# A four-layer graph network: fills moved to ScalarE's queue in shorter packets, crossing rows fetched during the first propagation step, queries and keys stored head by head

### Which function is being tuned?

```python
def L0(X, rows, cols):                       # attention over edges, NH = 8, DH = 16
    h = X @ W_in + b_in
    q = (h @ Wq + bq).reshape(N, DH, NH) * DH ** (-0.5)
    k = (h @ Wk + bk).reshape(N, DH, NH)
    v = (h @ Wv + bv).reshape(N, DH, NH)
    score = einsum('edh,edh->eh', q[rows], k[cols])
    p = exp(score - segment_max(score, rows)[rows])
    attn = p / segment_sum(p, rows)[rows]
    return segment_sum(attn[:, None, :] * v[cols], rows).reshape(N, H)

def L1(x, edge_index, edge_vals):            # ten propagation steps
    def body(_, h):
        return (1.0 - ALPHA) * segment_sum(edge_vals[:, None] * h[col], row) + ALPHA * x
    return fori_loop(0, 10, body, x)
```

### What does the change do?

Five things change together. Fills write packets of 3.2 KB (four parts of each row) in place of 12.8 KB, and the 20 fills of the attention stage are issued by ScalarE with four in flight, one a slot from slot -3; the break rows come in three parts. The scatters of the attention stage start at half the rate up to slot 18 and then run on an even schedule, and a group is known to have landed three groups later, not four. `Wq`, `bq`, `Wk` and `bk` are permuted on the host so that each head's 16 features lie side by side; the score reduction reads them so. In the first propagation step rows are loaded in four column parts, 96 of the 104 crossing rows are fetched before the last scatters have landed, and the remaining 8 after. The fold runs before the tail block instead of after it, its evacuations come after all additions, and two kept row blocks are reloaded without waiting for the step's end.

```diff
-        LOADS = (15 + S) * 16
+        LOADS = (16 + S) * 16
...
-            fill_unit(sp, d, c, 0)
-            fill_unit(sp, d, c, 1)
+            fill_unit(sp, d, c, 0, 2)
+            fill_unit(sp, d, c, 1, 2)
...
-def fill_unit(sp, d, c, n):
...
-    if n >= 2:
-        sp.wait_ge(c.fill_done[n % 2], 16 * (n // 2))
-        sp.sem_inc(c.filled, 1)
-    if n == 0:
-        sp.dma_start(d.A[NC * NC:TRASH].rearrange("(p r) -> p r", p=NG), c.zeros[0:NG, :]).then_inc(c.fill_done[0], 16)
-    else:
-        rows = d.A[(n - 1) * (P * NC):n * (P * NC)].rearrange("(p r) -> p r", p=P)
-        sp.dma_start(rows, c.zeros[:]).then_inc(c.fill_done[n % 2], 16)
+FILL_RING, FILL_PARTS = 4, 4
+
+
+def fill_unit(engine, d, c, n, in_flight):
+
+    if n >= in_flight:
+        before = n - in_flight
+        engine.wait_ge(c.fill_done[before % FILL_RING], 16 * (before // FILL_RING + 1))
+    first, size = (NC * NC, NG) if n == 0 else ((n - 1) * (P * NC), P)
+    rows = d.A[first:first + size * NC].rearrange("(k p r) -> p k r", k=FILL_PARTS, p=size)
+    engine.dma_start(rows, c.zeros[0:size, :].rearrange("p (k r) -> p k r", k=FILL_PARTS)).then_inc(
+        c.fill_done[n % FILL_RING], 16)
+
+
+def wait_filled(engine, c, units):
+
+    for n in range(units - FILL_RING, units):
+        engine.wait_ge(c.fill_done[n % FILL_RING], 16 * (n // FILL_RING + 1))
...
 def scattered_by(slot):
...
-    late = FILLS - FIRST_FILLS + 1
+    if slot < 1:
+        return 0
+    late = FILLS - FIRST_FILLS - 2
     if slot <= late:
-        return 2 * ((slot + RING - 1) // RING)
-    begun = 2 * ((late + RING - 1) // RING)
+        return 2 * ((slot + 2 * RING - 1) // RING)
+    begun = 2 * ((late + 2 * RING - 1) // RING)
     return begun + (2 * BESIDE_GATHERS - begun) * (slot - late) // (NG - 1 - late)
 
+LAG = 3
+EARLY = 96
...
-    if half == 0:
-        if g >= RING:
-            pool.wait_ge(c.scattered[b], g // RING * (G * 16))
-            pool.sem_inc(c.landed, 1)
+    if half == 0 and g >= LAG:
+        land(pool, c, g - LAG)
...
-                    if scatter and FIRST_FILLS + turn * RING + b < FILLS:
-                        fill_unit(sp, d, c, FIRST_FILLS + turn * RING + b)
...
+                if scatter and isinstance(turn, int) and FIRST_FILLS + AHEAD + turn * RING + b < FILLS:
+                    fill_unit(act, d, c, FIRST_FILLS + AHEAD + turn * RING + b, FILL_RING)
...
-                nc.vector.tensor_reduce(score[b % 2][:, :, 0:H], prod[:].rearrange("p t (d h) -> p t h d", h=H), AX,
+                nc.vector.tensor_reduce(score[b % 2][:, :, 0:H], prod[:].rearrange("p t (h d) -> p t h d", h=H), AX,
                                         ALU.add).then_inc(scored, 1)
...
-        extra, whole = ring[0][0:NG, :], ring[1][0:NG, :]
+        extra, whole = kept[2][0:NG, :], kept[KEEP - 1][0:NG, :]
+        FIRST_KEEP = KEEP - 1
+        PARTS = 4
...
+            def load_parts(target, k, done):
+                for part in range(PARTS):
+                    own = slice(part * (NC // PARTS), (part + 1) * (NC // PARTS))
+                    sp.dma_start(target[:, own], A[k][:, own]).then_inc(done, 16)
...
+                if k == TAIL - 3:
+                    sp.wait_ge(c.landed, EARLY)
+                    sp.wait_ge(one_used, 1)
+                    load_extra(0, EARLY)
             sp.wait_ge(c.landed, NG)
-            sp.wait_ge(used[0], turns + 1)
-            sp.dma_start(extra, d.A[NC * NC:TRASH].rearrange("(p r) -> p r", p=NG)).then_inc(extra_in, 16)
+            load_extra(EARLY, NG)
+            load_tail()
...
             for g in scatters:
+                if g == EARLY + LAG + 1:
+                    gather_whole(0, EARLY, c.halves)
...
-            tail_block(0)
-            pe.wait_ge(extra_in, 16)
+            pe.wait_ge(h_ready, len(quads))
+            pe.wait_ge(extra_in, 32)
             pe.wait_ge(h_crossed, 16)
             for n, ((a, z), (b, e)) in enumerate(zip(chunks, pieces)):
                 if n:
                     pe.wait_ge(added, n)
                 nc.tensor.matmul(p_fold[0:NG, 0:e - b], c.same_row[:], extra[:, b:e], start=True,
                                  stop=True).then_inc(folded, 1)
-                nc.tensor.matmul(p_chunk[n], h_cross[:], extra[:, a:z], start=False, stop=True).then_inc(block_done, 1)
+                nc.tensor.matmul(p_chunk[n], h_cross[:], extra[:, a:z], start=False, stop=False)
+            tail_block(0)
...
+    def by_head(v):
+        return v.reshape(v.shape[:-1] + (D // 8, 8)).swapaxes(-1, -2).reshape(v.shape)
```

More of the change, by code:

```diff
@@ L112, in begin @@
         cross_f = s.sb("cross_f", [NG, 1])
+        late_cross = s.sb("late_cross", [NG - EARLY, 1], I32)
+        late_f = s.sb("late_f", [NG - EARLY, 1])
         cross_row = s.sb("cross_row", [NG, NG], I32)
@@ L159, in _ @@
             sp.dma_start(cross_row[:], bc(d.crossing, 0, NG)).then_inc(loaded, 16)
+            sp.dma_start(late_cross[:], d.crossing[EARLY:NG].rearrange("(p o) -> p o", o=1)).then_inc(loaded, 16)
             sp.dma_start(group_bases[:], d.group_bases).then_inc(loaded, 16)
@@ L174, in _ @@
                 if q + 2 < FIRST_FILLS:
-                    fill_unit(sp, d, c, q + 2)
+                    fill_unit(sp, d, c, q + 2, 2)
             sp.wait_ge(loaded, LOADS + 16)
@@ L312, in _ @@
                   nc.vector.tensor_copy(first_base[:], by_slot[:, 0:1]),
-                  nc.vector.tensor_copy(cross_f[:], c.crossing[:]))
+                  nc.vector.tensor_copy(cross_f[:], c.crossing[:]),
+                  nc.vector.tensor_copy(late_f[:], late_cross[:]))
             out(3)
@@ L317, in _ @@
                   nc.vector.tensor_scalar(c.halves[:, 0:1], cross_f[:], 2.0, None, ALU.mult),
-                  nc.vector.tensor_scalar(c.halves[:, 1:2], cross_f[:], 2.0, 1.0, ALU.mult, ALU.add))
+                  nc.vector.tensor_scalar(c.halves[:, 1:2], cross_f[:], 2.0, 1.0, ALU.mult, ALU.add),
+                  *[nc.vector.tensor_scalar(c.late_halves[:, k:k + 1], late_f[:], 2.0, float(k), ALU.mult, ALU.add)
+                    for k in range(2)])
             flat = [tile[:].rearrange("r i s -> r (i s)") for tile in (c.starts_at, c.ends_at, c.unlike)]
@@ L755, in _, with pipeline @@
             dve.wait_ge(applied, QUADS)
-def pipeline(engine, slot, ahead, behind=0):
+def pipeline(engine, slot, ahead, behind=0, first=1):
     assert behind <= RING
-    first = 1
     last = (NG - ahead) // RING
@@ L792, in scattered_by, with land @@
 def scattered_by(slot):
-    late = FILLS - FIRST_FILLS + 1
+    if slot < 1:
+        return 0
+    late = FILLS - FIRST_FILLS - 2
     if slot <= late:
-        return 2 * ((slot + RING - 1) // RING)
-    begun = 2 * ((late + RING - 1) // RING)
+        return 2 * ((slot + 2 * RING - 1) // RING)
+    begun = 2 * ((late + 2 * RING - 1) // RING)
     return begun + (2 * BESIDE_GATHERS - begun) * (slot - late) // (NG - 1 - late)
+LAG = 3
+EARLY = 96
+def land(pool, c, g):
+    pool.wait_ge(c.scattered[g % RING], (g // RING + 1) * (G * 16))
+    pool.sem_inc(c.landed, 1)
 def scatter_half(pool, d, c, g, half):
     b = g % RING
-    if half == 0:
-        if g >= RING:
-            pool.wait_ge(c.scattered[b], g // RING * (G * 16))
-            pool.sem_inc(c.landed, 1)
+    if half == 0 and g >= LAG:
+        land(pool, c, g - LAG)
     for t in (2 * half, 2 * half + 1):
@@ L881, in stream_softmax @@
         gathered = [s.sem(f"gathered{b}") for b in ring]
-        brk_in = [s.sem(f"brk_in{k}") for k in two]
+        brk_in = [s.sem(f"brk_in{k}") for k in range(3)]
         (passed, began, gapped, awayed, picked, flipped, evacuated, expanded, multiplied, scored, turned, ran, topped,
@@ L889, in stream_softmax @@
         joined, asked, given, chained, fetched = (s.sem(n) for n in ("joined", "asked", "given", "chained", "fetched"))
-        EARLY = 8
+        BREAKS = [0, 8, 40, T]
+        AHEAD = 3
         STARTS = 3 + (2 if dots else 0) + (2 if scatter else 0)
@@ L920, in _, with load_breaks @@
             base_regs = [sp.alloc_register(f"{name}_base{t}") for t in streams]
-            def load_breaks(part, a, z):
+            def load_breaks(part):
+                a, z = BREAKS[part] * P + (1 if part else 0), BREAKS[part + 1] * P + 1
                 for t in streams:
@@ L924, in load_breaks @@
                         brk_in[part], 16)
-            load_breaks(0, 0, EARLY * P + 1)
-            unrolled = -(-(FILLS - FIRST_FILLS) // RING) if scatter else 1
-            for turn in range(unrolled):
+            load_breaks(0)
+            for turn in range(3):
                 for b in ring:
                     load(turn, b)
-                    if turn * RING + b == 2:
-                        load_breaks(1, EARLY * P + 1, T * P + 1)
-                    if scatter and FIRST_FILLS + turn * RING + b < FILLS:
-                        fill_unit(sp, d, c, FIRST_FILLS + turn * RING + b)
[L935 to L939, removed]
+                    if (turn, b) in ((0, 3), (2, 0)):
```

(103 more changed lines are left out.)

### What did one profiled run look like?

How to read it: one execution, slowest core, us unless ns; L and a number is a source line. 1 busy time by engine, 2 the same in 40 slices (tenths; PEclk the granted TensorE clock), 3 DMA queues, 4 the chain that set the end, 5 groups by cost and what they waited for, 6 DMA issues and landing times. The chain is left out here.

```text
span 3771.7 us, 65126 instructions
## 1 busy us (share of the span) xinstructions
PE 3108.8 (82%) x17339; PEld 2161.4 (57%) x17339; DVE 1989.5 (53%) x6084; ACT 1128.0 (30%) x3628; POOL 1716.4 (46%) x1715
## 2 busy tenths in 40 slices
PE   5577777777759699999999999986677765989997
PEld 3466666666545255555555555544555553988887
DVE  5789999999930000000000000027999986777776
ACT  2333333333310000000000000027888864333332
POOL 3457777777667200000000000016777754777774
PEclk8666666666679799999999999997888777999999
DMA  8964444343228585575575567544333322555553
GB/s 301 359 205 117 118 114 120 113 121 114 77 105 296 180 288 197 212 273 183 198 284 202 196 228 259 184 164 105 76 77 77 77 56 97 135 137 138 139 138 101
DMA packets 279319, 618.44 MB, mean 164 GB/s; under 512 B 111517, under 2 KB 196307, under 8 KB 250880
## 3 DMA queue, kind: packets, MB, share of 16 engines
q1 hardware_dynamic: 195920, 448.75, 34.7%
q0 software_dynamic: 80480, 166.61, 16.6%
q10 hardware_dynamic: 2848, 2.29, 0.2%
HBM read 557.59 MB, written 59.88 MB: 164 GB/s over the span
## 5 line engine op out<-in xcount | busy, mean ns | idle before, releaser
L1496 PE MATMUL prop_p_h<-prop_ring,all_acc 128*128 128x448 f32 (+1 forms) x2520 | 954.8, 539 | 12.2 <-DMA prop_ring<-scratch_A 12.2
L1496 PEld LDWEIGHTS prop_p_h<-prop_ring,all_acc 128*128 128x128 f32 x2520 | 476.9, 190 | 471.2 <-issue 458.2
L1545 DVE SCALAR_TENSOR_TENSOR all_acc<-prop_p_h,all_acc 128x448 f32<-128x448 f32 (+1 forms) x70 | 43.5, 621 | 1167.9 <-PE prop_p_h L1496 1163.0
L378 POOL COPY fin_w_row<-all_ident 128x128 f32<-128x128 f32 x1 | 0.3, 287 | 1212.9 <-POOLq L66 1212.9
L1709 PE MATMUL tp_p_sum<-tp_pick,tp_msg 128*128 128x128 f32 x4160 | 491.5, 278 | 70.2 <-DVE tp_msg L1664 70.1
L954 POOL DMA_INDIRECT attn_gat<-scratch_kv_rows,all_index x416 | 413.9, 995 | 254.5 <-issue 168.3
L1709 PEld LDWEIGHTS tp_p_sum<-tp_pick,tp_msg 128*128 128x128 f32 x4160 | 474.1, 193 | 88.0 <-issue 75.4
L1613 POOL DMA_INDIRECT tp_gat<-scratch_tp_rows,all_index x416 | 420.6, 1011 | 143.5 <-issue 104.5
L814 POOL DMA_INDIRECT scratch_A<-matrix_add,matrix_to x416 | 407.3, 979 | 154.2 <-issue 116.4
L954 POOL DMA_INDIRECT gat_gat<-scratch_xw_rows,all_index x416 | 406.6, 977 | 147.3 <-issue 127.3
L1575 ACT COPY all_acc<-prop_p_t 128x512 f32<-128x512 f32 (+1 forms) x70 | 37.8, 540 | 1358.8 <-PE prop_p_t L1472 1358.8
(11 more groups left out here) (251 smaller groups left out, 4897.6 us busy)
## 6 DMA issues: line engine op xcount, KB each, us to landing
prop_ring<-scratch_A SPq DMA_DIRECT2D x180, 1600.0 KB, 7.9
scratch_A<-fill_zeros SPq DMA_DIRECT2D x25, 1600.0 KB
attn_win<-scratch_q_rows SPq DMA_DIRECT2D x416, 64.0 KB
attn_key_row<-scratch_key SPq DMA_DIRECT2D x104, 256.0 KB
prop_kept<-scratch_A SPq DMA_DIRECT2D x8, 1600.0 KB, 16.9
attn_gat<-scratch_kv_rows,all_index POOLq DMA_INDIRECT x416
scratch_A<-matrix_add,matrix_to POOLq DMA_INDIRECT x416
gat_gat<-scratch_xw_rows,all_index POOLq DMA_INDIRECT x416
```

The costliest lines, as they stand in the source:

```text
L1496: last = nc.tensor.matmul(p_chunk[n], h[:, k, :], rows[:, a:z], start=k == 0, stop=ends)
L1545: nc.vector.scalar_tensor_tensor(ht[:, a:z], p_chunk[n], 1.0 - ALPHA, x01[:, a:z], ALU.mult, ALU.add).then_inc(evacuated, 1)
```

### What were the times without the change?

| What | Before |
| --- | --- |
| time, median of three | 3774.66 us |
| the profiled execution, its own time | 3773.53 us |
| its span in the trace | 3771.7 us |
| TensorE busy | 3108.8 us (82%) |
| VectorE busy | 1989.5 us (53%) |
| GpSimd busy | 1716.4 us (46%) |
| ScalarE busy | 1128.0 us (30%) |
| mean granted TensorE clock, share of full | 0.851 |
| last instruction of the attention stage on VectorE | 1047.5 us |
| first row-block matmul of step 1, of step 2 | 1116.80 us, 1305.03 us |

### Faster or slower?

The edit saved 0.74% of the run time.

| What | Before | After |
| --- | --- | --- |
| time, median of four | 3774.55 us | 3745.11 us |
| ratio to before, 95% interval | | 0.9926 (0.9914 to 0.9939) |
| the profiled execution, its own time; its span | 3773.53; 3771.7 us | 3747.05; 3745.3 us |
| VectorE busy; GpSimd busy | 1989.5; 1716.4 us | 1949.8; 1716.9 us |
| step from slot 2 to slot 3 of the attention stage | 24.05 us | 10.09 us |

The kernel is 0.74% faster. The spans differ by 26.4 us. By slot 3 (a slot is timed by the start of its score reduction) the new kernel is 14.4 us ahead, by slot 103 it is 18.1 us ahead, and the first propagation step adds 8.2 us.

The account below looks back on a forecast made before the run. The prediction took VectorE (92.79 of 100 us busy) and GpSimd's indirect DMA issues to be full at once in the attention stage; 3774.7 - 21 - 15 = 3738 us, range 3708 to 3764.

Parts of the forecast that it names:

- 21 us from the attention stage: Attention stage: 12 us from ending most of one long early gather wait, plus 9 us from 18 early slots.
- 15 us from the first propagation step: First propagation step: fetching most crossing rows early saves about 17 us, less 2.5 us for two more GpSimd issues.
- The rival: Attention stage: ScalarE, waiting for fills four back, makes 20 slots 10.2 us, 18 us lost; about 3778 us; slower given 0.06.
- that long wait: Early attention stage: one gather waits 17.95 us, against some 4 us usually, while fills hold the DMA; 12 us to gain.
- 18 slots gain about 0.5 us each (9 us): Early attention slots, about 9.3 us each up to 291 us, where GpSimd waits for VectorE: the shorter reduction shows.
- forecast 0.56 us left: Score reduction of 512 elements: 1072 ns falls to about 0.56 us, at the rate of the 2600-element reduction (2840 ns).
- I expect the slot to stay near 8.9 us: Attention slots from slot 18, 85 slots: GpSimd's 416 gathers and its scatters remain, so the shorter reduction is hidden.
- 2.96 a slot: Attention stage: the new schedule asks for 2.96 scatters a slot from slot 18, where it was 2.93 from slot 21.
- About 17 us, less 2.5 us for two more GpSimd issues, 15 us: First propagation step: early fetching removes the 6.91 us wait and the tail block ahead of it, and moves the store forward.

### Why was the prediction right, and where its reasons were not?

The forecast was 3738 us in a range of 3708 to 3764, 21 us from the attention stage and 15 us from the first propagation step; measured were 3745.11 us, in the traces 17.8 us up to the start of the first propagation step and 8.2 us in it. That the total came so near is in part luck: the gain of the attention stage has a cause that the forecast did not price, 9 us of it were expected from a shorter reduction that gave nothing, and of the 15 us in the propagation step 8 to 10 us came. The rival, that ScalarE's waits for fills would hold the attention chain at 10.2 us a slot, did not come about: from slot 3 to slot 21 a slot took 9.3 us.

**The main cause of the measured gain** is a part of the change that the forecast did not price: the break rows are loaded in three parts, not two, and ScalarE's first slots are written out, so that it waits for each part only when it needs it. Before, four broadcasts of 768 KB went out on SP's queue ahead of the loads of slot 3, and slot 3 came 24.05 us after slot 2, in the new kernel 10.09 us. With the split undone alone the kernel took 3761.33 us (ratio 0.9973 in place of 0.9926) and that step 26.10 us: 0.47%, some 18 us, of the gain gone. With the split and the written-out slots alone, put into the kernel before, it took 3752.71 us (ratio 0.995, 0.9934 to 0.9967), some 19 us faster. With the split alone and ScalarE's loop as it was, it took 3780.37 us (ratio 1.0014): the wait had moved to slot 6, where the loop asks for the last part. The Trainium skill, page "DMA: Bandwidth & Descriptors", section "Queues, rings and completion order", says that on each of a queue's rings descriptors are consumed in order; the trace agrees with small loads behind large ones: with the split undone the 64 KB loads of slot 3, issued by 89 us behind the four broadcasts, were waited for until 115 us.

**"Fills off SP's queue, in packets of 3.2 KB, should end most of that long wait (12 us)"**: the wait was the right one and its size nearly right (14 us), the cause was wrong. With the fills back on SP's queue the kernel took 3744.62 us, with 12.8 KB packets 3743.84 us, each no different from the whole change, and with both as before the change the split and the written-out slots alone gave the whole gain of this stage. The step failed because both the fills and the break rows were in the queue, and the forecast put the wait down to the fills alone.

**"18 slots gain about 0.5 us each (9 us)"**: from slot 3 to slot 21 the new kernel gained 1.8 us (166.9 for 168.7 us). The reduction did get shorter, by 0.39 us a slot (1072 to 686 ns; forecast 0.56 us left, measured 0.69), but these slots did not: with the layout alone put back the stretch took 169.3 us, and with the old layout, fills and schedule but the split break rows 165.5 us. What hides the reduction in these first slots was not tested.

**"GpSimd keeps its gathers and scatters ... I expect the slot to stay near 8.9 us, and the shorter reduction to be hidden"**: the slot stayed (9.02 to 8.99 us), for another reason. With 40 in place of 66 scatter groups in this stage GpSimd waited 1.9 us a slot and the slot was still 8.99 us, so GpSimd did not set it. What sets it is a round: VectorE works 6.0 us from the messages to its running maximum, nearly without a gap, and then 2.95 us pass on the path from that maximum over ScalarE's exponentials, TensorE and ScalarE's copy back to VectorE's messages; the product and the reduction run in the shadow of this path. Computing one 0.2 us instruction of that path before another took 0.21 us off the settled slot and 21 us off the kernel (3723.79 us). With the old layout the kernel took 3741.12 us, so the layout is worth nothing here: of its 40 us, 32 came back as waiting for ScalarE's copy (46.3 us where 14.1 had stood). The Trainium skill, page "Perfetto Trace Analysis", section "Identifying the Most-Contended Engine", advises to optimize the engine of highest occupancy first; VectorE was that engine, at 92.8%; taking 4 points off its busy time moved nothing, and exchanging two of its instructions, with the same work, moved 21 us. So the share named the engine here, and not which of its instructions the time hangs on; the runs decide that.

A slip beside this: the scatters do not start at half the rate, as the description of the change and the forecast (2.96 a slot) have it. The bound in the code is the old one with one group more, 12 halves at slot 18 and 132 at slot 103, which is 2.82 scatters a slot (120 halves of two over 85 slots). Since GpSimd did not set the slot, nothing follows from it for the time.

**"About 17 us, less 2.5 us for two more GpSimd issues, 15 us" in the first propagation step**, from fetching most crossing rows early: the gain came where it was forecast, and its cost was mis-sized. Counted from the last row block to the first matmul of step 2 the new order takes 36.8 us where 52.3 us stood, 15.5 us gained. Up to the fold's first matmul the wait of 6.91 us and the tail block are gone (11.4 us), and the tail block behind the fold costs 3.2 us. From the first transposes after that to step 2 it takes 13.5 us for 15.9 us. The fold itself takes 12.0 us for 17.0 us, which the forecast did not name. TensorE now comes to it straight from the last row block, and its granted clock was 1.00 (2.4 GHz) in all of it. Before, TensorE came to it after three waits of 12.24, 1.54 and 6.91 us, and the clock was 0.50 (1.2 GHz) for the fold's first 6.3 us: the first pair of matmuls took 1.82 us, now 0.92 us. The five alterations of this step were not tested one by one. But that last row block starts 155.5 us into the stage, not 148.2 us: 7.3 us lost where 2.5 us were expected. GpSimd's last scatter is 2.5 us later in the stage, as forecast; the load of the last rows goes out 5.0 us after the last issue of the scatter group that it waits for, not 2.2 us; and it takes 11.1 us to be used, not 9.1 us. Of these last 2.0 us, 1.3 us lie between the issues of the first and the last of the load's four column parts (1231.2 and 1232.5 us). Why the scatters land later stays open: the new kernel moves the crossing rows and gathers their targets beside them, but the DMA's share up to 1225 us, 0.95 to 1.07, is only a little above the 0.87 to 0.96 of the kernel before. Six executions of kernels with the new step took 190.6 to 192.3 us for it, three with the old one 200.5 to 202.3 us: a gain of 10 us on the average, where 15 us were forecast.

### What carries over to other kernels?

Time the start of every slot before reading averages: one step of 24 us among a hundred of 9 us was half of this gain, and the shares of busy time do not show it. When small loads are late, list all that was issued on their queue ahead of them, with its bytes, and remember that splitting a load helps only if its readers wait for the parts: a wait in a loop whose counter is a register is the same on every turn, so here it covered all parts from the first turn on. Not all the work of an engine at 93% counts: look for the path that leaves it and comes back, and ask which of its instructions run in that path's shadow.

### What did the runs show of the hardware that was not expected?

A reduction of 128 x 512 floats to 128 x 32 took 1072 ns reading every eighth element and 686 ns reading neighbours, about the 685 ns of the product of the same size. The forecast had taken 1.09 ns an element from a 2600-element reduction on one partition, 0.56 us; in this form it is 1.34 ns. An estimate from the two rows (2840 and 686 ns, 2600 and 512 elements) is 1.03 ns an element and about 0.16 us for each instruction, which a rate alone leaves out; the 128x1 step of the running maximum took 0.20 us.

The DMA moved less than shortly afterwards at the same busy share: in the kernel with the break rows in two parts, the four broadcasts of 768 KB took a median of 17.8 us from issue to landing. While they were in flight, beside fills and gathers, from 84 to 104 us, the DMA moved 163 to 358 GB/s, mostly under 280, at a share of 0.7 or more; from 107 to 113 us it moved 350 to 410 GB/s.
